# Constant products at the head of a mixture-of-experts tile loop, fewer of them in the first stage, expert tables on GpSimd

**Profiler page.** The page is one execution under the profiler, slowest core; times in us unless marked ns, Lnnn a source line. Parts: engine busy times, 40 slices in busy tenths (PEclk is TensorE's granted clock), DMA queues, the critical chain, the costliest instruction groups (busy, mean ns, idle before and its releaser), DMA issues.

```text
span 639.7 us, 15484 instructions
## 1 busy us (share of the span) xinstructions
PE 591.5 (92%) x4374; PEld 405.8 (63%) x4374; DVE 497.2 (78%) x1312; ACT 440.9 (69%) x749; POOL 437.0 (68%) x588
## 2 busy tenths in 40 slices
PE   7999889999884779999999999999999999999995
PEld 2243336776662456677777777777777777777773
DVE  5579994888889888898988888888776666666653
ACT  3759996998955648778777878777674555555542
POOL 4106660287875848888887888878888777777654
PEclk9989999999995899999999999999999999999998
DMA  8623001347447449999999999977998888899762
GB/s 268 217 49 93 1 1 51 99 145 223 139 133 248 127 109 195 241 175 196 190 178 187 168 166 190 213 113 111 157 183 121 152 139 141 140 141 140 132 103 34
DMA packets 164066, 92.88 MB, mean 145 GB/s; under 512 B 121476, under 2 KB 156948, under 8 KB 163988
## 3 DMA queue, kind: packets, MB, share of 16 engines
q1 hardware_dynamic: 149284, 72.31, 51.2%
q0 software_dynamic: 14080, 19.54, 20.0%
q10 hardware_dynamic: 624, 0.03, 0.1%
HBM read 44.68 MB, written 18.40 MB: 99 GB/s over the span
## 4 chain that ended last, share of the span: by engine, by line
PE 63%; DVE 16%; DMA 6%; ACT 6%; issue 5%; SPq 2%; POOL 1%; POOLq 0%; DVEq 0%; ACTq 0%
PE ps L709 34%; PE ps L760 17%; PE ps L567 3%; DVE big L1586 2%; DVE small L1219 2%; DMA small<-in_xT 2%; DMA small<-small 1%; PE ps L688 1%; DMA big<-in_Wu 1%; PE ps L585 1%; PE ps L655 1%; DVE big L1432 1%; DVE big L1229 1%; DVE small L1287 1%; DMA big<-in_low 1%
## 5 line engine op out<-in xcount | busy, mean ns | idle before, releaser
L709 PE MATMUL ps<-big,small 128*128 x1608 | 251.7, 313 | 2.3 <-ACT small L998 1.7
L709 PEld LDWEIGHTS ps<-big,small 128*128 128x128 f16 x1608 | 157.0, 98 | 80.8 <-issue 4.4
L1777 POOL DMA_INDIRECT out<-small x67 | 107.6, 1605 | 62.8 <-DVE small L1553 59.2
L760 PE MATMUL ps<-big,small 128*128 x1105 | 131.3, 273 | 1.0 <-DMA small<-small 1.0
L760 PEld LDWEIGHTS ps<-big,small 128*128 128x128 f16 x1105 | 106.4, 98 | 15.1 <-issue 1.2
L1004 ACT ACTIVATE small<-small 128x704 f16<-128x704 f32 x67 | 52.6, 786 | 71.9 <-DVE small L1528 71.5
L1544 DVE SCALAR_TENSOR_TENSOR small<-small 128x64 f16<-128x64 f32 (+1 forms) x134 | 72.6, 583 | 28.5 <-ACT small L1008 28.5
L1745 POOL DMA_INDIRECT small<-rows,small x67 | 79.3, 1184 | 21.0 <-issue 10.6
L1008 ACT ACTIVATE small<-small 128x704 f16<-128x704 f32 x67 | 59.1, 882 | 28.1 <-DVE small L1538 28.1
L1528 DVE SCALAR_TENSOR_TENSOR small<-ps,small 128x704 f32<-128x704 f32 x67 | 63.5, 947 | 18.8 <-PE ps L709 16.9
L1753 POOL TENSOR_SCALAR small<-small 128x1 f32<-128x1 f32 x67 | 71.6, 1069 | 0.0
(11 more groups left out here) (266 smaller groups left out, 1042.0 us busy)
## 6 DMA issues: line engine op xcount, KB each, us to landing
big<-in_Wg SPq DMA_DIRECT2D x8, 704.0 KB, 4.8
big<-in_Wu SPq DMA_DIRECT2D x8, 704.0 KB, 5.8
big<-in_Wd SPq DMA_DIRECT2D x8, 640.0 KB, 5.0
rows<-small SPq DMA_DIRECT2D x8, 518.0 KB, 5.2
big<-in_xT SPq DMA_DIRECT2D x8, 512.0 KB, 6.9
small<-in_xT SPq DMA_DIRECT2D x16, 256.0 KB, 4.6
out<-big SPq DMA_DIRECT2D x16, 256.0 KB, 3.9
small<-small SPq DMA_TRANSPOSE x92, 3.3
```

The lines of the kernel that those rows point to most:

```text
L709: m = e.matmul(ps[:, 2 * j + h, 0:352], xsT_(t)[:, 2 * xp + k, :], bigh[:, bass.ds(o + (4 * j + 2 * wp + k) * I + 352 * h, 352)], start=(n ...
L760: m = e.matmul(ps[:, 7, 0:H], hTE_(t)[:, hc_, :], bigh[:, bass.ds(o + 8 * I + (6 * wp + c) * H, H)], start=(n == 0), stop=(n == len(terms) ...
L1777: e.indirect_dma_start(out=out[:, :], out_offset=bass.IndirectOffsetOnAxis(ap=IT[:, t:t + 1], axis=0), in_=yw_(t), in_offset=None, compute ...
```

**Timings so far.**

| what | value |
|---|---|
| median of three runs | 641.14 us |
| the profiled execution | 641.35 us, span 639.7 us |
| TensorE matmul, busy | 591.5 us (92%) |
| VectorE, ScalarE, GpSimd, busy | 497.2, 440.9, 437.0 us |
| chain that ended last, by engine | TensorE 63%, VectorE 16%, DMA 6%, ScalarE 6% |
| granted TensorE clock, 0 to 40 us | 1.00 |
| granted TensorE clock, 190 to 195, 195 to 210, 210 to 215 us | 0.94, 0.50, 0.85 |
| TensorE busy in 195 to 200, 200 to 205, 205 to 210 us | 0.54, 2.79, 4.31 us |
| `table_experts` on VectorE | from 232.51 us; the next product of a tile (L1528) begins at 234.18 us |
| GpSimd busy in 220 to 225, 225 to 230 us | 2.50, 0.00 us |

**Reference program.**

```python
# layer 0: per batch a low-rank adapter, then a fake-quantised FFN
t = einsum('bsd,brd->bsr', x, A[lang]);  c = einsum('bsr,bdr->bsd', t, B[lang]) + emb[lang]
cq = fake_quant(c)                       # scale = sigmoid(clip) * max|c| / 127 over the whole tensor
h = fake_quant(silu(cq @ q(w_gate).T) * (cq @ q(w_up).T))
x = x + h @ q(w_down).T
# layer 1: per batch an adapter with layer norm, then a mixture of 9 experts, top 2
a = relu(x @ W1[lang] + b1[lang]) @ W2[lang] + b2[lang]
y = layernorm(x + a) * gamma[lang] + beta[lang]
probs = softmax(y @ Wr);  w, idx = top_k(probs, 2);  w = w / sum(w)
out = x + sum over the two experts e of w_e * ((silu(y @ Wg[e]) * (y @ Wu[e])) @ Wd[e])
```

**Patch.** Three constant products ahead of each expansion are left only for the first and the last batch. Ten constant products each are put behind `slots_first()` and between the first two `piece_top`. The low half of the third weight piece is made on VectorE after the first tile's scale and the fourth tile's row remainder, where it came before both. `table_experts` goes from VectorE to GpSimd: the sum over nine columns becomes four additions, it starts when the rows of the tiles are known (`slotF`), and with `table_scales` it stands before the gathers of tiles 5 to 8.

```diff
@@ -251,7 +251,7 @@
                  "gt tT cT wev sig xm sil ub w2g hy x1 relu sq bsc ex w2s hsum hhi xhi sg ha hhi2 "
                  "wq mx rg sc cs xb xq prod prodp hmx dg one hqv hqa x1T yl vpe g rstd aff lgt rt df oh place pos route "
                  "pm perm first tb slotF offI turnI oneof U hsc lo xlo xsT hid hsc2 hlo2 yw wc w "
-                 "pq lh hot pv slots ix it st0 st1 st2 st3 xd0 xd1 xd2 add0 add1 xk0 xk1 xst0 xst1 xst2 par0 par1 par2 hT0 hT1 hT2 xs0 xs1 xs2 xs3 xs4 "
+                 "pq lh hot pv te slots ix it st0 st1 st2 st3 xd0 xd1 xd2 add0 add1 xk0 xk1 xst0 xst1 xst2 par0 par1 par2 hT0 hT1 hT2 xs0 xs1 xs2 xs3 xs4 "
                  "tgh tgl gvs gvv hl0 hl1 hl2 hl3").split()
         names += [f"in{b}" for b in range(NB)] + [f"hp{n}" for n in range(AHEAD)]
         S = {n: ctx.enter_context(nc.semaphore("s_" + n)) for n in names}
@@ -578,7 +578,8 @@
 
             def expand(b):
                 w.wait_ge("cT", 2 * b - 2)
-                keep_busy(3, 2 + 2 * (b % 2))
+                if b == 0 or b == last:
+                    keep_busy(3, 2 + 2 * (b % 2))
                 w.wait_ge("tT", b + 1)
                 w.wait_ge(f"in{b}", 32)
                 for k in range(2):
@@ -845,9 +846,11 @@
             rank(last - 1)
             keep_busy(6, 0)
             slots_first()
+            keep_busy(10, 0)
             w.wait_ge("it", 1)
             rank(last)
             piece_top(0)
+            keep_busy(10, 0)
             piece_top(1)
             keep_busy(10, 0)
             turn_rows(0)
@@ -1484,18 +1487,6 @@
                 e.tensor_scalar(r16[:, rest], rowF[:, rest], 1.0 / 128, None, ALU.mult)
                 e.tensor_scalar(slotF[:, rest], rowF[:, rest], pcol, None, ALU.add).then_inc(S["slotF"], 1)
 
-            def table_experts():
-                e.tensor_reduce(e72, GE, AX, ALU.add).then_inc(S["tb"], 1)
-                w.wait_ge("tb", w.up("tb"))
-                e.tensor_scalar(d72[:, 0:1], e72[:, 0:1], float(E), None, ALU.is_equal)
-                e.tensor_tensor(d72[:, 1:TILES], e72[:, 1:TILES], e72[:, 0:TILES - 1], ALU.subtract).then_inc(S["tb"], 1)
-                w.wait_ge("tb", w.up("tb"))
-                e.tensor_scalar(e72, e72, float(E - 1), float(2 * EW), ALU.min, ALU.mult).then_inc(S["tb"], 1)
-                w.wait_ge("tb", w.up("tb"))
-                e.tensor_copy(offI, e72).then_inc(S["offI"], 1)
-                e.tensor_copy(turnI, d72).then_inc(S["turnI"], 1)
-
-
             def x_lo(t):
                 w.wait_ge("xhi", t + 1)
                 if t >= 2:
@@ -1648,7 +1639,6 @@
                     times(t - 1)
                 if t == 1:
                     table_rows()
-                    piece_lo(2, (0, 1))
                 if t == 2:
                     hot_rest(1)
                 if t == TILES:
@@ -1662,6 +1652,8 @@
                     h_scale(t - 1)
                 if t + 2 < TILES:
                     x_lo(t + 2)
+                if t == 1:
+                    piece_lo(2, (0, 1))
                 if SOLO <= t + 1 < XD:
                     evac_rows(t + 1)
                 if t == TILES:
@@ -1678,7 +1670,6 @@
                     hot_rest(0)
                 if t == 2:
                     token_rows(2, SOLO, TILES - SOLO, it72)
-                    table_experts()
                 if t == 3:
                     for n in range(3):
                         unscale(n)
@@ -1719,8 +1710,25 @@
                     m = e.tensor_scalar(lohot[:, 8 * b + i, :], ioP, slot8[:, i:i + 1], value[:, 4 * b + i % 4:4 * b + i % 4 + 1], ALU.is_equal, ALU.mult)
                 m.then_inc(S["lh"], 1)
 
+            def table_experts():
+                w.wait_ge("slotF", 1)
+                e.tensor_tensor(one_of[:, :, 0:4], GE[:, :, 0:4], GE[:, :, 4:8], ALU.add).then_inc(S["te"], 1)
+                w.wait_ge("te", 1)
+                e.tensor_tensor(one_of[:, :, 4:6], one_of[:, :, 0:2], one_of[:, :, 2:4], ALU.add).then_inc(S["te"], 1)
+                w.wait_ge("te", 2)
+                e.tensor_tensor(one_of[:, :, 6], one_of[:, :, 4], one_of[:, :, 5], ALU.add).then_inc(S["te"], 1)
+                w.wait_ge("te", 3)
+                e.tensor_tensor(e72, one_of[:, :, 6], GE[:, :, 8], ALU.add).then_inc(S["te"], 1)
+                w.wait_ge("te", 4)
+                e.tensor_scalar(d72[:, 0:1], e72[:, 0:1], float(E), None, ALU.is_equal)
+                e.tensor_tensor(d72[:, 1:TILES], e72[:, 1:TILES], e72[:, 0:TILES - 1], ALU.subtract).then_inc(S["te"], 1)
+                w.wait_ge("te", 5)
+                e.tensor_scalar(e72, e72, float(E - 1), float(2 * EW), ALU.min, ALU.mult).then_inc(S["te"], 1)
+                w.wait_ge("te", 6)
+                e.tensor_copy(offI, e72).then_inc(S["offI"], 1)
+                e.tensor_copy(turnI, d72).then_inc(S["turnI"], 1)
+
             def table_scales():
-                w.wait_ge("offI", 1)
                 e.tensor_scalar(one_of[:, :, 0:1], GE[:, :, 0:1], -1.0, 1.0, ALU.mult, ALU.add)
                 e.tensor_tensor(one_of[:, :, 1:E - 1], GE[:, :, 0:E - 2], GE[:, :, 1:E - 1], ALU.subtract)
                 e.tensor_copy(one_of[:, :, E - 1], GE[:, :, E - 2])
@@ -1824,11 +1832,12 @@
             for t in range(TILES + 3):
                 if 2 <= t < TILES + 2:
                     weigh(t - 2)
+                if t == 2:
+                    table_experts()
+                    table_scales()
                 if 2 <= t <= 3:
                     gather(2 * t + 1)
                     gather(2 * t + 2)
-                if t == 2:
-                    table_scales()
                 if 4 <= t < TILES - 5:
                     gather(t + 5)
                 if t >= 3:
```

**After the run.** Run time stayed within half a per cent, down by 0.4%.

The changed kernel takes 639.86 us (median of 20 runs, 637.66 to 641.74) against 641.85 us for the kernel before in the same rounds (640.71 to 646.94). The ratio is 0.996, with a 95% interval of 0.9948 to 0.9972: about 2 to 2.6 us faster, where 6.1 us were forecast.

What follows compares the result with a forecast made beforehand. TensorE was taken to pace the first stage, with VectorE capping the clock's gain at the head; 641.1 - 3.8 (first stage) - 2.3 (head) = 635.0 us, range 631.0 to 639.0, both gains expected to reach the end.

Steps and rivals of the forecast that it cites:

- the first stage: Batches 1 to 6, TensorE setting the pace: dropping three constant products (0.76 us) per batch takes 4.6 us off; 3.8 us counted.
- the head of the tile loop: Start of the tile loop: added constant products, the third piece's later remainder and the moved expert tables together gain 2.3 us.
- The clock at the first gate product of the tile loop: Ten constant products in each of two pauses bring TensorE's clock back before 207.8 us; VectorE caps the gain at about 1 us.
- The low half of the third weight piece: At the head, this 1.80 us VectorE remainder at 217.91 us moves under ScalarE's work and gives back about 0.6 us.
- The tables: At the head, 1.7 us of VectorE work moves to GpSimd, idle at 225 to 230 us; 0.7 us gain counted.
- The strongest way to the other side: First-stage clock falls, ten half-clock products overrun the 2.78 us pause, tables hold the next gather: 645 us; chance of slower 0.06.

**Why the prediction was wrong.**

The forecast was 635.0 us, from 3.8 us in the first stage and 2.3 us in the head of the tile loop. Measured were 639.86 us against 641.85. **The main cause: the first stage gave all it was to give, and the head, which was to add, took about half of it back, mainly because the expert tables, moved to GpSimd, collide with VectorE and stand in the way of the next gather.** With the first stage's edit alone the kernel took 637.19 us (ratio 0.9919); with the head's edits alone 644.12 against 641.81 us (1.0032); with the full change but the tables back on VectorE 637.10 us (0.9914, against 0.996 with them on GpSimd). The profiled executions show 0.8 to 1.9 us of the tables' cost directly: from VectorE's gate-up product of the second tile (tile 1) to the conversion of the first rows that the later list brings, 14.1 to 15.1 us pass with the tables ahead of the gather, and 13.2 to 13.4 us in four of the five executions without them there (14.4 us in the fifth, whose rows came 1.0 us late).

- **The first stage: right, and sized too small.** The prediction took three constant products of 0.76 us from each of six batches, 4.6 us, and kept only 3.8, fearing that ScalarE would set the pace. The last expansion came 4.75 us earlier, ScalarE still had 1.6 us of idle time behind the expansions, and the edit alone gave 4.6 us by the medians. In its profiled execution the last tile's product came 4.09 us earlier, so the gain went through the stages between. In the changed kernel's own execution TensorE reached a wait for VectorE sooner, its clock fell behind the wait, and 1.1 us went there.
- **The clock at the first gate product of the tile loop: this step failed.** The prediction counted 1 us for it and said that ten products in each of two pauses would have the clock back by then, so that it takes 2.0 us instead of 3.70. In the changed kernel it took 3.43 us, with the products as the only edit 3.64 us. The clock did come back (1.00 from 196 to 204 us in the changed kernel), and fell again in pauses of 1.0 to 1.3 us that followed (0.50 from 206 to 208 us). But pairs of kernels whose programs are the same up to this product differ as much: 3.43 us in the changed kernel and 1.96 with only the tables back on VectorE; 3.64 us with the products alone and 1.97 with all of the head's edits, behind nearly the same pauses (1.29, 1.28 and 0.98 us); and, without any added product, 3.70 us in the kernel before and 1.96 with the tables moved. So the added products do not decide it; whatever does, it changes from one execution to the next. Where the clock was up, VectorE's first product of the loop came 1.0 to 1.2 us earlier relative to the ordering of the experts in three of four executions (0.4 in the fourth), so the 1 us that this step was to bring is real; but the clock was up in two of the four executions with the added products and in two of the four without, and no run shows that the products bring it. The Trainium skill, "TensorE: Matmul & The Clock Gate", section "What's actually happening", says that the number of slow matmuls differs from run to run with the gate's phase; the traces agree that it differs, with 1.96 and 3.43 us for one product behind the same program. The phase itself no run here shows.
- **The low half of the third weight piece: right and small, as far as shown.** The forecast was 0.6 us for making it later on VectorE. In the changed kernel the first tile's scale came 4.12 us earlier where its product came 2.57 earlier, and VectorE's 0.60 us of idle time ahead of the low half of that tile is gone; VectorE's two large matrices start 0.45 us earlier than the product's shift alone gives. In the two other kernels with this edit it was 0.68 and 0.69 us, in the four without it between 0.08 us earlier and 0.21 us later. By itself this part was not run.
- **The tables: the sign was wrong.** The prediction gave them 0.7 us of gain, since they free VectorE of 1.7 us and GpSimd was idle from 225 to 230 us. It saw that the gather was the longer path, but named a gather held by the tables only as the way to the other side and put no cost on it in its sum. The tables were put ahead of the gather in GpSimd's program. Alone they made the kernel 643.16 us (ratio 1.0026): the list of rows was ready at 231.07 us and its gather started at 234.65, 3.58 us behind it, of which 2.7 us came back because the later transfer was quicker (2.81 us against 5.47). With the same tables behind the first two gathers the ratio was 0.9999 (0.9977 to 1.002) and the gather started 0.27 us behind the list, but there they stretched an operation of VectorE by 0.8 us; how the cost divides between the order and the stretching is open. GpSimd's idle time was no measure of room either: it was idle from 222.59 us in the kernel before, and with the tables put in they began only at 226.69 us, because two operations ahead of them were stretched by VectorE's to 2.56 and 2.63 us.
- **In the changed kernel itself** the two collided the other way round in the profiled execution: the tables were through in time, but the second of VectorE's two large 16-bit matrices took 2.92 us instead of 2.38 and a subtraction of 67 columns 0.97 instead of 0.23, so the list of rows came only 1.2 us earlier than before, where tile 1's product had been 3.03 us ahead.

The timeline of the changed kernel at that collision:

```profile
222.67 0.81 POOL L1715 TENSOR_TENSOR small<-small 128x288 f32<-128x288 f32 x1
223.56 2.53 POOL L1717 TENSOR_TENSOR small<-small 128x144 f32<-128x144 f32 x1
...
229.87 1.02 POOL L1733 TENSOR_TENSOR small<-small 128x504 f32<-128x504 f32 x1
...
231.70 1.07 POOL L1753 DMA_INDIRECT small<-rows,small  x1 [0.34 <-DVE small L1389]
```

```profile
222.81 2.92 DVE L1349 TENSOR_TENSOR big<-small 128x2144 f16<-128x2144 f16 x1
...
230.01 0.97 DVE L1387 TENSOR_TENSOR small<-small 128x67 f32<-128x67 f32 x1
...
237.01 0.43 DVE L1494 TENSOR_TENSOR small<-small 128x256 f16<-128x256 f32 x1 [3.46 <-ACT small L987]
```

By the times, VectorE's matrix waits for GpSimd's addition begun just before it, GpSimd's next addition (144 columns, 0.5 us elsewhere) for the matrix, and VectorE's subtraction for GpSimd's scale table. The last line is the price: VectorE idles 3.46 us for the rows that the gather brings.

The strongest way to the other side that the prediction named, products that overrun their pause and tables that hold the gather, was half right: the products fitted, the tables held the gather.

What stays open: the medians put the tables' cost at 0.26 to 0.46%, 1.7 to 3.0 us, and the profiled executions show 0.8 to 1.9 us of it; where the rest goes, beyond a slow gate product of tile 4 (3.70 us at half clock with the tables alone, 1.96 before), was not found. Nor is it settled whether the twenty products cost anything. Alone they stand at 1.0021 (1.0002 to 1.004); beside the first stage's edit and the later low half of the third weight piece they cost nothing that the times show (0.9914 with them, 0.9919 with the first stage's edit alone). And the profiled execution of the changed kernel lost 2 us between tiles 12 and 36, 1.4 us of it at waits for DMA transposes; no other lost more than 0.5 us there.

**What to carry to other kernels.**

Before work moves to an engine that looks idle, read what follows it in that engine's program: if a gather or a store that others wait for stands behind it, the move lengthens their path, and all the more when the two engines stretch each other's operations, and time freed on the other engine turns into waiting for the same data. Constant products that keep TensorE's clock up cost their full time where TensorE already sets the pace; here dropping them gave 0.8%. Constant products put into a pause were no sure way to bring the work behind it to full clock: with the same program ahead of it one product took 3.43 us in one execution and 1.96 us in another, so such a step is judged by the medians of many runs and not by one trace.

**What the runs showed of the hardware.**

- While VectorE makes a 16-bit matrix of 2,144 columns (2.38 us), a GpSimd operation on a single column takes 2.53 to 2.63 us instead of 0.3 to 0.4: begun at 218.20 us in the run with the tables back on VectorE, it ended at 220.73, 0.08 us after the matrix. In the changed kernel the same is seen from the other side: the matrix took 2.92 us when GpSimd's addition had begun 0.14 us ahead of it. The Trainium skill, "SBUF — State Buffer", section "SBUF: two separate sides", says that the shared port pair of the two engines "is an **exclusive lock**, not a bandwidth split"; these rows agree. Which of the two began first is not always what decides: the operation at 218.20 us began 0.07 us ahead of the matrix by the records and still waited for it.
- TensorE's clock is not the same from one execution to the next at the same place. At the start of the quantised FFN it fell to half either before VectorE's quantising was done, at no cost, or after it, which put the fourth of VectorE's gate-up products there 1.1 us later. In the four executions in which TensorE kept full clock ahead of that wait, it waited longer and the clock fell behind it; in the changed kernel 3.07 us of idle time, then two products in 1.03 us instead of 0.59. The first gate product of the tile loop took 1.96 or 3.43 us behind one and the same program.
- The gate product of tile 4 follows a pause of 2.2 to 4.3 us in all eight executions. It ran at full clock (1.96 us) in two of them, after 3.2 us of pause, and partly or wholly at half clock (2.71 to 3.70 us) in six, one of them after only 2.24 us.
